# Expert stages with the up product of a block and the down product of the block before interleaved by chunks

## The diff under test

All blocks are unrolled. TensorE does chunk f of the up product of block n, and then two of the 2 x 4 (2 x 8) pieces of the down product of block n-1; the rows of block n+1 are turned in the middle of the chunks. The split of the weights of block n+1 (and of the down weight of block n) is dealt out between the chunks on ScalarE and VectorE by a table (`work`), in layer 1 in halves (`CUTS = 2`). GpSimd splits the down weight of layer 0 as before and the second half of that of layer 1. The raw weights and the hidden activations have two buffers, `whole` has four. In layer 1 ScalarE rounds the hidden chunks with odd numbers, VectorE the even ones. The copies of indices on GpSimd, the initial semaphore increments and the activation that loads the table of ScalarE ahead of a block are gone.

```diff
+    UP = len(names) - 1
+    CUTS = 1 if layer == 0 else 2
     with Phase(core, f"experts{layer}") as ph:
-        raw = [ph.sb(f"{n}_raw", sh) for n, sh in zip(names, shapes)]
-        w = [[[ph.sb(f"{n}_{part}{q}", sh, R) for part in ("high", "low")] for n, sh in zip(names, shapes)] for q in range(2)]
+        raw = [[ph.sb(f"{n}_raw{q}", [P, KD, FF] if j < UP else [P, FC, D]) for j, n in enumerate(names)] for q in range(2)]
+        w = [[[ph.sb(f"{n}_{part}{q}", [P, KD, FF] if j < UP else [P, FC, D], R) for part in ("high", "low")]
+              for j, n in enumerate(names)] for q in range(2)]
         xs = [ph.sb(f"xs{q}", [HALF, 2, D]) for q in range(2)]
         xsT = [[ph.sb(f"xsT_{part}{q}", [P, KD, SL], R) for part in ("high", "low")] for q in range(2)]
-        hid = [ph.sb(f"hid_{part}", [P, FC, SL], R) for part in ("high", "low")]
-        whole = ph.sb("whole", [P, 2, SL])
+        hid = [[ph.sb(f"hid_{part}{q}", [P, FC, SL], R) for part in ("high", "low")] for q in range(2)]
+        whole = ph.sb("whole", [P, 4, SL])
         ys = [ph.sb(f"ys{q}", [HALF, 2, D]) for q in range(2)]
         ps1, psX, psY = ([ph.ps(f"{n}{j}") for j in range(2)] for n in ("ps1", "psX", "psY"))
-        w_in = [ph.plain(f"w_in{j}") for j in range(NW)]
-        x_in, b_in = ([ph.plain(f"{n}{q}") for q in range(2)] for n in ("x_in", "b_in"))
-        w_high, w_low = ([ph.sem(f"{n}{j}") for j in range(NW)] for n in ("w_high", "w_low"))
-        y_out, done, turned = ([ph.sem(f"{n}{q}") for q in range(2)] for n in ("y_out", "done", "turned"))
-        xsT_high, xsT_low, multiplied, taken, hid_high, hidden, y_ready, y_taken = (ph.sem(n) for n in (
-            "xsT_high", "xsT_low", "multiplied", "taken", "hid_high", "hidden", "y_ready", "y_taken"))
-        passed, pool_passed, which_ready = (ph.sem(n) for n in ("passed", "pool_passed", "which_ready"))
+        w_in = [[ph.plain(f"w_in{q}{j}") for j in range(UP + 1)] for q in range(2)]
+        x_in, b1_in, b2_in, y_out = ([ph.plain(f"{n}{q}") for q in range(2)] for n in ("x_in", "b1_in", "b2_in", "y_out"))
+        w_high, w_low = ([ph.plain(f"{n}{j}") for j in range(UP + 1)] for n in ("w_high", "w_low"))
+        (down_low, turned, xsT_high, xsT_low, multiplied, first_ready, taken, rounded, rounded_by_act, split, y_ready, y_taken) = (ph.plain(n) for n in (
+            "down_low", "turned", "xsT_high", "xsT_low", "multiplied", "first_ready", "taken", "rounded", "rounded_by_act", "split", "y_ready", "y_taken"))
...
-        which = ph.sb("which", [P, 2, 5, 1], I32)
-        NWHICH = 2 if layer == 0 else 5
-        table = TableLoad(ph, ACT.Silu if layer == 0 else ACT.Gelu)
-        ph.credit()
...
+        def cut(buf, j, k):
+            n = buf.shape[1] // CUTS
+            return buf[:, k * n:(k + 1) * n, :]
+        def by_act(f):
+            return layer == 0 or f % 2 == 1
+        def wait_split(engine, n, j):
+            if j < UP:
+                engine.wait_ge(w_low[j], CUTS * (n + 1))
+            else:
+                engine.wait_ge(down_low, n + 1)
+                if layer == 1:
+                    engine.wait_ge(w_low[j], n + 1)
...
+                def split_down(n):
+                    pool.wait_ge(w_high[UP], CUTS * (n + 1))
+                    high, low = w[n % 2][UP]
+                    pool.tensor_tensor(cut(low, UP, CUTS - 1), cut(raw[n % 2][UP], UP, CUTS - 1), cut(high, UP, CUTS - 1).bitcast(F32),
+                                       ALU.subtract).then_inc(down_low, 1)
+                rows_of(0)
+                if layer == 1:
+                    for j in range(UP + 1):
+                        load(0, j)
+                    load_b1(0)
+                rows_of(1)
+                if layer == 1:
+                    for j in range(UP + 1):
+                        load(1, j)
+                for n in range(NX):
+                    if n + 2 < NX:
+                        rows_of(n + 2)
+                        if layer == 1:
+                            for j in range(UP):
+                                load(n + 2, j)
+                    if layer == 1:
+                        if n + 1 < NX:
+                            load_b1(n + 1)
+                        load_b2(n)
+                    split_down(n)
+                    if layer == 1 and n + 2 < NX:
+                        load(n + 2, UP)
 
...
+                def up(n, f):
+                    q = n % 2
+                    if f == 0:
+                        pe.wait_ge(xsT_low, n + 1)
+                        for j in range(UP):
+                            wait_split(pe, n, j)
+                    if n * FC + f > 1:
+                        pe.wait_ge(taken, n * FC + f - 1)
+                    for j, ps in enumerate((ps1, ps3) if layer == 0 else (ps1,)):
+                        for k in range(KD):
+                            last = three_products(nc, ps[f % 2][:, 0:SL], [part[:, k, f * P:(f + 1) * P] for part in w[q][j]],
+                                                  [part[:, k, :] for part in xsT[q]], k == 0, k == KD - 1)
+                    last.then_inc(multiplied, 1)
+                def down(n, g):
+                    q = n % 2
+                    h, f = divmod(g, FC)
+                    if g == 0:
+                        wait_split(pe, n, UP)
+                        if n > 1:
+                            pe.wait_ge(y_taken, n - 1)
+                    if h == 0:
+                        pe.wait_ge(split, n * FC + f + 1)
+                    last = three_products(nc, psY[q][0:HALF, h * D:(h + 1) * D], [part[:, f, h * HALF:(h + 1) * HALF] for part in hid[q]],
+                                          [part[:, f, :] for part in w[q][UP]], f == 0, f == FC - 1)
+                    if g == 2 * FC - 1:
+                        last.then_inc(y_ready, 1)
...
+                turn(0)
+                for n in range(NX + 1):
                     for f in range(FC):
-                        pe.wait_ge(taken, CREDIT + n * FC + max(f - 1, 0))
-                        for j, ps in enumerate((ps1, ps3) if layer == 0 else (ps1,)):
-                            for k in range(KD):
-                                last = three_products(nc, ps[f % 2][:, 0:SL], [part[:, k, f * P:(f + 1) * P] for part in w[q][j]],
-                                                      [part[:, k, :] for part in xsT[q]], k == 0, k == KD - 1)
-                        last.then_inc(multiplied, 1)
-                    if more:
-                        turn(n + 1, i + q, 1 - q)
-                    pe.wait_ge(w_low[-1], CREDIT + n + 1)
-                    pe.wait_ge(y_taken, CREDIT + n)
-                    for h in range(2):
-                        for f in range(FC):
-                            if h == 0:
-                                pe.wait_ge(hidden, CREDIT + n * FC + f + 1)
-                            last = three_products(nc, psY[q][0:HALF, h * D:(h + 1) * D],
-                                                  [part[:, f, h * HALF:(h + 1) * HALF] for part in hid],
-                                                  [part[:, f, :] for part in w[q][-1]], f == 0, f == FC - 1)
-                    last.then_inc(y_ready, 1)
-                turn(0, 0, 0)
-                steps(pe, step)
+                        if n < NX:
+                            up(n, f)
+                        if f == FC // 2 - 1 and n + 1 < NX:
+                            turn(n + 1)
+                        if n:
+                            for g in range(2 * f, 2 * f + 2):
+                                down(n - 1, g)
 
...
+                def round_weights(n, j, k):
+                    if k == 0:
+                        act.wait_ge(w_in[n % 2][j], 16 * (n // 2 + 1))
+                        if j == UP and n > 1:
+                            act.wait_ge(y_ready, n - 1)
+                    nc.scalar.copy(cut(w[n % 2][j][0], j, k), cut(raw[n % 2][j], j, k)).then_inc(w_high[j], 1)
+                def nonlinear(n, f):
+                    m = n * FC + f
+                    act.wait_ge(multiplied, m + 1)
+                    if layer == 0:
+                        if m > 1:
+                            act.wait_ge(taken, m - 1)
+                        nc.scalar.activation(act1[:, f % 2, :], ps1[f % 2][:, 0:SL], ACT.Silu).then_inc(first_ready, 1)
+                    else:
+                        if f == 0:
+                            act.wait_ge(b1_in[n % 2], 16 * (n // 2 + 1))
+                        if m > 3:
+                            act.wait_ge(split, m - 3)
+                        nc.scalar.activation(whole[:, m % 4, :], ps1[f % 2][:, 0:SL], ACT.Gelu, bias=b1[n % 2][:, f:f + 1]).then_inc(taken, 1)
+                def round_hid(n, f):
+                    m = n * FC + f
+                    act.wait_ge(taken, m + 1)
+                    if n > 1:
+                        act.wait_ge(y_ready, n - 1)
+                    nc.scalar.copy(hid[n % 2][0][:, f, :], whole[:, m % 4, :]).then_inc(rounded_by_act, 1)
```

(165 more changed lines are left out.)

65 lines of the change are left out of this document (22 added, 43 removed).

## The computation

```python
# layer 0, one expert: xs are the rows picked for it
y = silu(xs @ w1) * (xs @ w3) @ w2
# layer 1, one expert
y = gelu(flat @ w1[e].T + b1[e], approximate=False)
y = y @ w2[e].T + b2[e]
out = out + y * cw[:, None]
```

## The kernel as it stood

| | us |
|---|---|
| median of 3 runs | 2116.07 (2114.86 to 2119.13) |
| the profiled execution's own time | 2116.0 |
| its span in the trace | 2114.2 |
| TensorE matmul busy | 1646.3 (78%) |
| VectorE busy | 1280.3 (61%) |
| ScalarE busy | 1021.4 (48%) |
| GpSimd busy | 896.0 (42%) |
| first and last split of turned rows (line 1896), both expert stages | 639.9 and 2017.5 |

### Profiler output for the unedited kernel

The page is one execution under the profiler, slowest core; times in us unless marked ns, Lnnn a source line. Parts: engine busy times, 40 slices in busy tenths (PEclk is TensorE's granted clock), DMA queues, the critical chain, the costliest instruction groups (busy, mean ns, idle before and its releaser), DMA issues. The chain is left out here.

```text
span 2114.2 us, 44734 instructions
## 1 busy us (share of the span) xinstructions
PE 1646.3 (78%) x15006; PEld 1329.7 (63%) x15006; DVE 1280.3 (61%) x3146; ACT 1021.4 (48%) x2430; POOL 896.0 (42%) x900
## 2 busy tenths in 40 slices
PE   1899996379957884059999999999999537889940
PEld 1777774367746774036776777767776437888840
DVE  3577776466645664555556555655555446888855
ACT  1677774232205553046655666556665305666620
POOL 1555552110005553454555444554443106666634
PEclk9999998589968998569999999999999658999975
DMA  2100000210005663300000000000000015555622
GB/s 63 32 26 26 25 18 2 60 45 1 0 20 174 185 179 95 122 21 9 9 9 10 15 9 9 8 9 16 9 2 2 1 34 200 189 191 197 206 88 69
DMA packets 72525, 125.81 MB, mean 60 GB/s; under 512 B 16894, under 2 KB 52458, under 8 KB 67242
## 3 DMA queue, kind: packets, MB, share of 16 engines
q1 hardware_dynamic: 54890, 63.07, 10.1%
q0 software_dynamic: 17472, 60.60, 8.9%
HBM read 108.95 MB, written 14.64 MB: 58 GB/s over the span
## 5 line engine op out<-in xcount | busy, mean ns | idle before, releaser
L1157 DVE CUSTOM_DVE_ANT_0 L_xattn_wq<-attn_psS,attn_off 100x361 f32<-100x361 f32 x256 | 135.6, 530 | 255.7 <-PE attn_psS L1018 255.7
L1104 ACT ACTIVATE L_xattn_wo<-L_xattn_wq,attn_least 100x361 f32<-100x361 f32 x256 | 153.0, 598 | 159.0 <-DVE attn_least L1157 158.3
L1283 POOL TENSOR_TENSOR attn_rms<-attn_rms,minus_half 128x16 f32<-128x16 f32 (+1 forms) x64 | 186.6, 2916 | 5.3
L692 ACT ACTIVATE attn_probs<-attn_masked,attn_least 100x361 f32<-100x361 f32 x256 | 151.5, 594 | 22.8 <-DVE attn_least L739 14.9
L739 DVE CUSTOM_DVE_ANT_0 attn_masked<-attn_psS,attn_off 100x361 f32<-100x361 f32 x256 | 120.9, 525 | 15.8 <-PE attn_psS L593 15.8
L745 DVE COPY attn_probsT<-attn_psT 128x300 f32<-128x300 f32 x224 | 96.2, 465 | 52.1 <-PE attn_psT L603 52.1
L448 PE MATMUL experts_ps<-experts_xsT_high,experts_w_high 128*128 128x256 f32 x320 | 99.5, 311 | 35.2 <-ACT experts_whole L1881 24.2
L1024 PEld LDWEIGHTS attn_psT<-identity,L_xattn_wo 100*128 100x128 f32 (+1 forms) x768 | 80.8, 151 | 67.7 <-issue 58.4
L1163 DVE COPY attn_probsT<-attn_psT 128x300 f32<-128x300 f32 x256 | 119.2, 466 | 1.4 <-PE attn_psT L1024 1.4
L1913 DVE TENSOR_TENSOR experts_hid_low<-experts_whole,experts_hid_high 128x256 fp32r<-128x256 f32 (+1 forms) x224 | 96.2, 429 | 38.9 <-ACT experts_hid_high L1877 33.5
L1900 DVE TENSOR_TENSOR experts_w_low<-experts_w_raw,experts_w_high 128x2048 fp32r<-128x2048 f32 x40 | 91.8, 2296 | 40.9 <-ACT experts_w_high L1864 40.8
(11 more groups left out here) (360 smaller groups left out, 5563.7 us busy)
## 6 DMA issues: line engine op xcount, KB each, us to landing
experts_ew_raw<-in_L_ffn_ew_dram SPq DMA_DIRECT2D x48, 512.0 KB, 5.0
attn_ctx_raw<-in_ctx_dram SPq DMA_DIRECT2D x32, 361.0 KB, 3.1
results_dram<-experts_ys SPq DMA_DIRECT2D x20, 256.0 KB
results_dram<-experts_ys SPq DMA_DIRECT2D x16, 250.0 KB
rows_dram<-x_normed SPq DMA_DIRECT2D x2, 1600.0 KB
shared_w<-in_L_ffn_sw_dram SPq DMA_DIRECT2D x6, 512.0 KB, 6.5
x_tokens<-in_x_dram SPq DMA_DIRECT2D x1, 1600.0 KB
out_dram<-x_tokens SPq DMA_DIRECT2D x4, 400.0 KB
```

The source lines that it names most:

```text
L692: nc.scalar.activation(probs[:, i % 8, :], masked[:, i % 4, :], ACT.Exp, bias=least[:, q, h:h + 1], scale=-1.0, accum_out=total[:, q, h:h ...
L1104: nc.scalar.activation(probs[:, i % 4, :], masked[:, i % 2, :], ACT.Exp, bias=least[:, h:h + 1], scale=-1.0, accum_out=total[:, h:h + 1]). ...
L1157: nc.vector.tensor_tensor_reduce(masked[:, i % 2, :], psS[i % 2][0:S, 0:KEYS], off[:, b % 2, :], 1.0, 3e38, ALU.add, ALU.min, least[:, h:h ...
L1283: pool.tensor_tensor(rms[0:rows, t, :], rms[0:rows, t, :], core.half[0:rows, 0:HEADS], ALU.pow).then_inc(rms_ready, 1)
```

## Forecast, written ahead of the run

TensorE was taken as nearly the limit in both expert stages. About 9 us from layer 1, nothing from layer 0 and 1 to 2 us from removed work gave 2116 less 10, 2106 us, range 2085 to 2124.

## Timing with the edit

The kernel needs nearly the same time, 0.35% less.

The changed kernel took 2108.31 us (median of 6 runs, 2102.47 to 2111.04) against 2115.02 us before (6 runs, 2113.6 to 2119.13): ratio 0.9965, 95% interval 0.9952 to 0.9978. The profiled execution is the one of 2111.04 us, with a span of 2109.3 us.

A forecast was written before the change was run, and what follows sets the result against it.

The forecast's parts named there:

- TensorE is near its limit: Expert stages: TensorE busy 26.92 us of 30 in layer 1, 24.59 in layer 0, at full granted clock.
- The bound: Expert stages: at best about 3 us in 30 can come back in layer 1 and 5 in layer 0.
- a stall of about 1.0 us: Layer 1 block edge: chain of about 3.3 us against 2.3 us of TensorE work; 1.0 us stall instead of 1.5.
- A block of layer 1 is 14.2 us: Layer 1: 100 matmuls at 0.127 us, 12.7 us, plus about 1.5 us waiting; about 9 us saved over 19 blocks.
- a stall of 2.0 us that equals the idle time of before: Layer 0: 2.0 us stall per block equals the earlier idle time, 2 us a block, so layer 0 gives nothing.
- The chain had been counted as 4.9 us: Layer 0: 4.9 us from the end of up product 2, where TensorE has 24 matmuls, 2.9 us.
- 1 to 2 us from work that goes: Credit rounds and table loads that go may give 1 to 2 us.
- The way to slower: Layer 0: chain grows 0.7 us a block beside GpSimd's split, unrolled instructions arrive late; 2126 us; slower 0.18.
- The way to more: Both layers: pieces start early enough that both stalls vanish, about 2060 us; given little chance.

## Looking back

### Why the prediction was right in its time, and which terms were off

The change saves 6.7 us of 2115 (ratio 0.9965). This is the difference of two larger effects. In the expert stage of layer 1 the interleaving takes away TensorE's waits for the Gelu output: a block goes from 14.05 to 13.13 us, and with layer 1 changed alone the kernel took 2098.9 us, 17.0 us less than before. In layer 0 TensorE now waits 1.88 us at the start of every block for the split of the second weight, and in five of 13 steady blocks runs at half clock for 15 or 16 matmuls after that, which makes such a block 1.54 us longer; layer 0 as a whole costs 9.4 us, by the difference of 2108.3 us and 2098.9 us (7.5 us by its stage in the traces). The forecast was 2106 us, 10 less than before, as 9 from layer 1, nothing from layer 0 and 1 to 2 from work that goes.

- **TensorE is near its limit, with at best 3 us in 30 to win in layer 1, and the gap there is the wait for the Gelu output.** The gap was right. With all the buffers and pieces of the change but without the interleaving, waits for the Gelu output were back (16.6 us in 180) and the kernel took 2122.5 us, 14.2 us more than with it. The bound was too low: with the weight pieces of layer 1 dealt out earlier a block took 11.98 us in place of 14.05, which is 4.4 us in 30.
- **In layer 1 the next block's up product must wait for the last half of its weight, a stall of about 1.0 us.** Right: 0.96 us in the trace, by the chain that was named, from the Gelu of chunk 6 over ScalarE's two roundings (a hidden chunk, the half weight) to VectorE's 1.23 us split. The trace put it down to issue; with the half dealt out two chunks earlier it was gone, a block took 11.98 us and the kernel 2087.3 us.
- **A block of layer 1 is 14.2 us, 12.7 us of matmuls and 1.5 us of waiting, so 0.5 us a block comes back.** This term was mis-sized. The 0.127 us a matmul came from busy time over the count, and that busy time holds the modelled ends of matmuls that stand before a gap and the longer first ones behind it (0.39 us each, against 0.28 us). Without waits a matmul took 0.119 us (253 in 30 us). So a block of 100 is 12.0 us, and before the change some 2.0 us were waiting and restarting, not 1.5. What came back was 0.92 us a block, and the layer gave 17 us in place of 9.
- **Layer 0: a stall of 2.0 us that equals the idle time of before, so nothing.** The stall was right, at 1.88 us, behind VectorE's splits of the two up weights (1.22 us each) and a chunk's product and split between them. The chain had been counted as 4.9 us, of which the pieces named make 4.0; in one block it took 4.4 us (724.1 to 728.6 us). Undisturbed blocks were even shorter than before, 10.98 against 11.25 us. The step that failed is "equals": it took idle time as interchangeable. Before, TensorE stood still twice in a block, 1.5 and 0.4 us, and the clock stayed at 1.00. After, it stood still once, 1.88 us, and in five of the 13 blocks from 670 to 821 us the clock fell to 0.50, 1.1 to 1.6 us after the restart: 1.54 us more in each, 7.7 us in all. Without these the 13 blocks would have been 3.5 us shorter than before, about what the first two and the last block lose (3.1 us), so the sum would have been the nothing that was forecast. With the weight pieces dealt out earlier in layer 0, the long wait and the drops went together: the clock was 1.00 from 660 to 780 us, and the kernel took 2078.3 us.
- **1 to 2 us from work that goes (initial semaphore increments, table loads).** No run measured this by itself. With that work gone and the new buffers in place, but without the interleaving, a block of layer 1 took 13.95 us against 14.05 before: an estimate of 2 us for all of these over 19 blocks.
- **The way to slower: 0.7 us more a block in layer 0, by a longer chain of VectorE, which works beside GpSimd's split, and by late instructions.** The cause was there, but off the chain: in the eight undisturbed blocks the split of a hidden chunk that VectorE started beside GpSimd's split took 1.5 us in place of 0.41, and the stall behind it was 1.88 us with it and without it. VectorE's weight splits took the 1.22 us that they had before. The loss, 7.7 us over 13 blocks or 0.6 us a block, came by the clock. Nothing in the waits of the changed kernel points to late instructions; the one wait without a releaser was VectorE's.
- **The way to more: pieces early enough that the stalls vanish.** It did not come with this change, but it needed only other tables of what is dealt out behind which chunk: 30 us in layer 0, 21 us in layer 1, each alone against the changed kernel. The two together were not run.

That the total came out within 2.3 us is luck: layer 1 gave 8 us more than forecast, and layer 0 lost 9 us that were not seen. What makes the clock fall in one block and not in the next, after the same 1.88 us, is open; it is not chance, since it fell in the same five of the 13 blocks in all three traces with this layer 0. That the drop follows from the wait is argued and not shown by itself: it rests on runs where the wait was gone or in two parts, which changed the order of other work too.

### What to carry to other kernels

When work is dealt out between the chunks of a pipeline, look at the chunk behind which the last piece of the next block stands, add up its chain to the first consumer, and compare it with the work that the consumer has left; here a table with the same pieces one to three chunks earlier was worth more than the change itself (21 and 30 us against 6.7). Take the cost of a matmul from the start-to-start distance in a stretch without waits, not from busy time over count. Do not take idle time of TensorE as interchangeable: here one gap of 1.88 us a block came with drops of the clock, and two gaps of nearly the same sum did not.

### What the runs showed of the hardware

Not expected: with a gap of 1.88 us a block TensorE's granted clock fell to half in part of the blocks (0.91 to 0.98 over stretches of 20 us from 660 to 820 us), while gaps of 1.5 and 0.4 us in the old code, with about the same sum, kept 1.00 from 665 to 805 us. Where the longest gap was 1.1 us, with the weight pieces of layer 0 dealt out earlier, it was 1.00 too. The Trainium skill, "TensorE: Matmul & The Clock Gate", section "HAM oscillation — how this bites in real kernels", tells of a kernel whose wait in each round sends the clock back to half every time; here a wait of 1.88 us in every block did so in five blocks of 13.

VectorE and GpSimd took longer where some of their work lay side by side. In layer 0 a split of a hidden chunk took 0.41 us alone; started beside GpSimd's weight split it took 1.5 us in the changed kernel, and 2.29 us with the weight pieces dealt out earlier, where GpSimd's split grew from 2.38 to 3.06 us. In layer 1 with the pieces dealt out earlier, VectorE's rounding of a hidden chunk took 2.5 us beside GpSimd's split, against 0.28 us elsewhere. Other VectorE instructions beside that split kept their time (the product of a chunk, 0.42 us).
